# Merged per-sample weights built in plain fp32 from host-laid 27-row tiles on four row strips

## The edit

The host lays the task vectors and the bases of W1 and W2 into one array: strips of 27 rows (3 weight rows times 9), four strips on 128 partitions, each 128 columns wide, zeros in between. The kernel loads it in 18 sets of 640 columns through five buffers. For each set TensorE does up to 20 plain fp32 products of 27 rows, on the four row strips in turn, each with 3 x 32 columns of gate factors, into four banks; two halves of PSUM alternate. ScalarE evicts two of the four banks and VectorE the other two, in runs of 96 columns, so the weights lie in SBUF with the sample as the innermost index. The rounding, the low parts and the three-product split are gone. The copies into the staging tile now read one sample at a step of 32 elements; those of W1 for the first two samples move from ScalarE to GpSimd and come once the sets of W1 are evicted. The biases have a tile of their own. Cut to its core:

```diff
-FW = F + 5
+NJ = 3
+KM = NJ * (E + 1)
+ROWS = 2 * F
+NM = -(-ROWS // (4 * NJ))
+SETS = -(-NM // 5)
+W1_SETS = -(-F // (20 * NJ))
...
-        w1m = take(B * FW).rearrange("p (b f) -> p b f", b=B)
-        w2m = take(B * F).rearrange("p (b f) -> p b f", b=B)
-
-        tvc = sb("tvc", [P, 2, 1024], scope=early)
+        wm = take(NM * 4 * NJ * B).rearrange("p (n i a) -> p i n a", i=4, a=NJ * B)
+        wrow = arena[:, 0:NM * 4 * NJ * B].rearrange("p (f b) -> p f b", b=B)
+
+        tvc = sb("tvc", [P, 5, 5 * P], scope=early)
...
-        def merged_dst(w, c, s):
-
-            if w == 0:
-                return w1m[:, :, 0:F].rearrange("p b (j g) -> p g j b", j=8)[:, bass.ds(c * 8 + 2 * s, 2)]
-            v = w2m[:, :, :].rearrange("p b (k j g) -> p g k j b", k=4, j=8)
-            return v[:, bass.ds(c * 2 + s // 2, 1), 2 * (s % 2):2 * (s % 2) + 2].rearrange("p a k j b -> p (a k) j b")
+        def merged_out(s, i):
+
+            n = min(5, NM - 5 * s)
+            return wm[:, i, 5 * s:5 * s + n, :], bank[4 * (s % 2) + i][:, 0:n * NJ * B].rearrange("p (c a) -> p c a", c=n)
+
+        def merged_for(w, b):
+
+            return wrow[:, w * F:(w + 1) * F, bass.ds(b, 1)].rearrange("p f b -> p (f b)")
...
-            sp.wait_ge(S("tvc_zero"), 2)
-
-
-            for w, (tv, base) in enumerate((("tv_W1", "W1"), ("tv_W2", "W2"))):
-                tvr = ffn[tv].rearrange("e (j g) c -> (e j) (g c)", j=8)
-                bsr = ffn[base].rearrange("(j g) c -> j (g c)", j=8)
-
-                def load(n, r):
-
-                    for half in range(2):
-                        if not (is_known(n) and n == 0):
-
-                            sp.wait_ge(S("mg_low"), n * 8 + (4 * r + 2 * half - 6))
-                        at, cols = (n * 2 + (r - 8 * w)) * 1024 + 512 * half, slice(512 * half, 512 * half + 512)
-                        sp.dma_start(tvc[0:64, r, cols], tvr[:, bass.ds(at, 512)]).then_inc(S(f"tv_in{r}{half}"), 16)
-                        sp.dma_start(tvc[64:72, r, cols], bsr[:, bass.ds(at, 512)]).then_inc(S(f"tv_in{r}{half}"), 16)
-                if w == 0:
-                    load(0, 0)
-                    load(0, 1)
-                with sp.Fori(1 if w == 0 else 4, 4 if w == 0 else 8) as n:
-                    for r in range(2):
-                        load(n, r)
+
+            def load(n, r):
+
+                if not (is_known(n) and n == 0):
+                    sp.wait_ge(S("mg_mm"), n * 5 + (r - 4))
+                sp.dma_start(tvc[:, r, :], mrows[:, bass.ds((n * 5 + r) * 5 * P, 5 * P)]).then_inc(S(f"tv_in{r}"), 16)
+            for r in range(5):
+                load(0, r)
+            with sp.Fori(1, SETS // 5) as n:
+                for r in range(5):
+                    load(n, r)
+            for r in range(SETS % 5):
+                load(SETS // 5, r)
...
-            with pool.Fori(0, 8) as n:
-                for r in range(2):
-                    for s in range(4):
-                        pool.wait_ge(S("mg_high"), n * 8 + (4 * r + s + 1))
-                        pool.tensor_tensor(mg_low[:, s, :], tvc[:, r, s * 256:(s + 1) * 256],
-                                           mg_high[:, s, :].bitcast(F32), ALU.subtract).then_inc(S("mg_low"), 1)
-            pool.wait_ge(S("mg_act"), 32)
-            pool.wait_ge(S("mg_dve"), 32)
+            pool.wait_ge(S("mg_act"), W1_SETS)
+            pool.wait_ge(S("mg_dve"), W1_SETS)
+            for t in range(2):
+                pool.tensor_copy(wst[:, t, 0:F], merged_for(0, t)).then_inc(S("f_w1_first"), 1)
+            pool.wait_ge(S("mg_act"), SETS)
+            pool.wait_ge(S("mg_dve"), SETS)
 
             def stage_w(t, r):
                 reuse(pool, S("f_y"), t, 2)
-                pool.tensor_copy(wst[:, r, F:2 * F], w2m[:, bass.ds(t, 1), :].rearrange("p a f -> p (a f)")).then_inc(S("f_w2"), 1)
+                pool.tensor_copy(wst[:, r, F:2 * F], merged_for(1, t)).then_inc(S("f_w2"), 1)
             run_steps(pool, B, 0, stage_w, 2)
...
-            def merge(n, r):
-                for s in range(4):
-                    pe.wait_ge(S("mg_low"), n * 8 + (4 * r + s + 1))
-                    if not (is_known(n) and n == 0):
-
-                        pe.wait_ge(S("mg_act" if s % 2 == 0 else "mg_dve"), n * 4 + (2 * r + s // 2 - 3))
-                    for k in range(2):
-                        dst, at = bank[4 * r + s][:, k * 256:(k + 1) * 256], slice(k * P, (k + 1) * P)
-                        pe.matmul(dst, mg_high[:, s, at], gb_high[:, :], start=True, stop=False, skip_group_check=True)
-                        pe.matmul(dst, mg_high[:, s, at], gb_low[:, :], start=False, stop=False, skip_group_check=True)
-                        mm = pe.matmul(dst, mg_low[:, s, at], gb_high[:, :], start=False, stop=True, skip_group_check=True)
-                    mm.then_inc(S("mg_mm"), 1)
-            pe.wait_ge(S("bm_copied"), 1)
-            for r in range(2):
-                merge(0, r)
-            with pe.Fori(1, 8) as n:
-                for r in range(2):
-                    merge(n, r)
-            pe.wait_ge(S("mg_act"), 32)
-            pe.wait_ge(S("mg_dve"), 32)
+            def merge(n, r, h):
+                pe.wait_ge(S(f"tv_in{r}"), n * 16 + 16)
+                for c in range(min(5, NM - 5 * (5 * n + r))):
+                    for i in range(4):
+                        mm = pe.matmul(bank[4 * h + i][:, c * NJ * B:(c + 1) * NJ * B], tvc[32 * i:32 * i + KM, r, c * P:(c + 1) * P],
+                                       gblk[32 * i:32 * i + KM, :], start=True, stop=True, skip_group_check=True)
+                mm.then_inc(S("mg_mm"), 1)
+            for s in range(SETS):
+                if s == 1:
+                    pe.wait_ge(S("bm_copied"), 1)
+                if s >= 2:
+                    pe.wait_ge(S("mg_act"), s - 1)
+                    pe.wait_ge(S("mg_dve"), s - 1)
+                merge(s // 5, s % 5, s % 2)
...
                 if live(t, 0, B):
-                    pe.wait_ge(S("f_w1"), t + 1)
+                    if is_known(t) and t < 2:
+                        pe.wait_ge(S("f_w1_first"), t + 1)
+                    else:
+                        pe.wait_ge(S("f_w1"), t - 1)
...
-            for w in range(2):
-                with act.Fori(4 * w, 4 * w + 4) as n:
-                    for r in range(2):
-                        for s in (0, 2):
-                            act.wait_ge(S("mg_mm"), n * 8 + (4 * r + s + 1))
-                            act.copy(merged_dst(w, n * 2 + (r - 8 * w), s),
-                                     bank[4 * r + s].rearrange("p (g j b) -> p g j b", g=2, j=8)).then_inc(S("mg_act"), 1)
+            for s in range(SETS):
+                act.wait_ge(S("mg_mm"), s + 1)
+                for i in range(2):
+                    ins = act.copy(*merged_out(s, i))
+                ins.then_inc(S("mg_act"), 1)
...
+                    if not is_known(t) or t >= 2:
+                        reuse(act, S("f_mm"), t, 2)
+                        act.copy(wst[:, r, 0:F], merged_for(0, t)).then_inc(S("f_w1"), 1)
...
-            dve.tensor_tensor(gblk[0:72, :, :], gcol[:, :].unsqueeze(1).to_broadcast([72, 8, B]),
-                              C("jmask", 72).unsqueeze(2).to_broadcast([72, 8, B]), ALU.mult).then_inc(S("gblk_set"), 1)
-            dve.wait_ge(S("gblk_set"), 1)
-            dve.wait_ge(S("tvc_zero"), 2)
-            dve.tensor_copy(gb_high[:, :], gblk[:, :, :].rearrange("p j b -> p (j b)")).then_inc(S("gb_split"), 1)
-            dve.wait_ge(S("gb_split"), 1)
-            dve.tensor_tensor(gb_low[:, :], gblk[:, :, :].rearrange("p j b -> p (j b)"), gb_high[:, :].bitcast(F32), ALU.subtract).then_inc(S("gblk_ready"), 1)
+            dve.tensor_tensor(gblk[:, :].rearrange("p (j b) -> p j b", b=B), gcol[:, :].unsqueeze(1).to_broadcast([P, NJ, B]),
+                              C("jmask").unsqueeze(2).to_broadcast([P, NJ, B]), ALU.mult).then_inc(S("gblk_ready"), 1)
             dve.wait_ge(S("bm_mm"), 1)
-            dve.tensor_copy(w1m[:, :, F:F + 5].rearrange("p b k -> p k b"), bank[6][:, 0:5 * B].rearrange("p (k b) -> p k b", k=5)).then_inc(S("bm_copied"), 1)
-            def high(n, r, s):
-
-                if s % 2 == 0:
-                    dve.wait_ge(S(f"tv_in{r}{s // 2}"), n * 32 + 32)
-                if not (is_known(n) and n == 0 and r == 0):
-                    dve.wait_ge(S("mg_mm"), n * 8 + (4 * r + s - 3))
-                dve.tensor_copy(mg_high[:, s, :], tvc[:, r, s * 256:(s + 1) * 256]).then_inc(S("mg_high"), 1)
-
-            def take(w, n, r, s):
-
-                dve.wait_ge(S("mg_mm"), n * 8 + (4 * r + s + 1))
-                dve.tensor_copy(merged_dst(w, n * 2 + (r - 8 * w), s),
-                                bank[4 * r + s].rearrange("p (g j b) -> p g j b", g=2, j=8)).then_inc(S("mg_dve"), 1)
-
-            def merge(w, n, last=False):
-
-                for r in range(2):
-                    following = (n, 1) if r == 0 else (n + 1, 0)
```

(109 more changed lines are left out.)

## The computation

```python
# B, S, D, F, E = 32, 141, 128, 512, 8 here: the shapes come from the tensors
gh = jax.nn.relu(jnp.einsum('bsd,hd->bsh', x, gfc1_w) + gfc1_b)
g = (jnp.einsum('bsh,eh->bse', gh, gfc2_w) + gfc2_b).mean(axis=1)
W1m = W1 + jnp.einsum('be,efd->bfd', g, tv_W1)
b1m = b1 + g @ tv_b1
W2m = W2 + jnp.einsum('be,edf->bdf', g, tv_W2)
b2m = b2 + g @ tv_b2
...
h = jax.nn.relu(jnp.einsum('bsd,bfd->bsf', x, W1m) + b1m[:, None, :])
out = jnp.einsum('bsf,bdf->bsd', h, W2m) + b2m[:, None, :]
```

## Baseline

| what | value |
|---|---|
| median of three runs | 875.97 us |
| the profiled execution | 877.61 us, span 875.7 us |
| busy share of PE, VectorE (DVE), ScalarE (ACT), GpSimd (POOL) | 80%, 64%, 52%, 40% |
| 165 to 223 us (merge): PE, DVE, ACT, POOL busy | 54.51, 54.71, 36.77, 46.56 us of 58.00 |
| 223 to 286 us (per-sample layer): PE, DVE, ACT, POOL busy | 62.30, 31.89, 36.62, 19.27 us of 63.00 |
| granted TensorE clock in the two | 0.94 and 1.00 |
| DMA in the two | 72 and 0 GB/s |

### Its profile

How to read it: one execution, slowest core, us unless ns; L and a number is a source line. 1 busy time by engine, 2 the same in 40 slices (tenths; PEclk the granted TensorE clock), 3 DMA queues, 4 the chain that set the end, 5 groups by cost and what they waited for, 6 DMA issues and landing times.

```text
span 875.7 us, 17687 instructions
## 1 busy us (share of the span) xinstructions
PE 696.7 (80%) x5411; PEld 589.5 (67%) x5411; DVE 563.0 (64%) x1466; ACT 455.1 (52%) x1192; POOL 348.7 (40%) x568
## 2 busy tenths in 40 slices
PE   3878999899999688999998898474779776787720
PEld 2436986788899345888887777363668775677710
DVE  4944663799555784688987876563657655565514
ACT  5546446566655567677766665052346444444410
POOL 0210000388333351222454864885501454454542
PEclk9979999899999877899999989767889999988965
DMA  7100000032000999800000000001204555555528
GB/s 218 35 28 1 1 2 0 23 88 80 0 0 0 290 360 356 260 2 2 3 2 20 27 20 20 31 24 43 105 27 172 207 192 204 201 193 200 183 82 275
DMA packets 63421, 87.07 MB, mean 99 GB/s; under 512 B 8609, under 2 KB 48318, under 8 KB 63103
## 3 DMA queue, kind: packets, MB, share of 16 engines
q1 hardware_dynamic: 53791, 73.39, 25.4%
q0 software_dynamic: 5344, 10.80, 3.7%
q10 hardware_dynamic: 4224, 2.10, 0.8%
HBM read 24.70 MB, written 37.19 MB: 71 GB/s over the span
## 4 chain that ended last, share of the span: by engine, by line
PE 48%; issue 16%; DVE 14%; ACT 10%; another core or an unknown queue 4%; POOL 3%; DMA 2%; DVEq 1%; SPq 1%; POOLq 0%; ACTq 0%
PE ps L1105 3%; PE ps3b L1145 2%; PE ps3a L1132 2%; PE ps3a L1173 2%; PE ps3a L1175 2%; PE ps3b L1050 2%; PE ps3a L1050 2%; PE ps L1040 2%; PE ps3a L1040 2%; PE ps3a L1174 2%; DVE hT L676 1%; DVE h_f L1978 1%; PE ps L1173 1%; PE ps L1175 1%
## 5 line engine op out<-in xcount | busy, mean ns | idle before, releaser
L826 POOL DMA_INDIRECT rows_by_token<-yrow,homei x93 | 90.9, 977 | 120.6 <-DVE yrow L1996 96.5
L1444 ACT CAST h_hi<-h_f 128x384 fp32r<-128x384 f32 x86 | 44.1, 513 | 99.1 <-DVE h_f L1978 64.0
L708 POOL TENSOR_TENSOR mg_low<-tvc,mg_high 128x256 fp32r<-128x256 f32 x64 | 46.2, 742 | 55.4 <-DVE mg_high L1609 55.4
L1393 ACT ACTIVATE arena<-ps3a,arena 128x141 f32<-128x141 f32 x192 | 56.0, 390 | 12.3 <-DVE arena L1862 7.4
L1978 DVE TENSOR_TENSOR h_f<-ps,h_s 128x384 f32<-128x384 f32 x43 | 23.9, 557 | 59.1 <-remote 32.7
L2001 DVE TENSOR_TENSOR h_lo<-h_f,h_hi 128x384 fp32r<-128x384 f32 x86 | 48.1, 559 | 17.8 <-ACT h_hi L1444 11.0
L1838 DVE RECIPROCAL arena<-ps 128x141 f32<-128x141 f32 x32 | 33.3, 1042 | 32.6 <-PE ps L1108 24.4
L1862 DVE TENSOR_REDUCE arena<-ps3a 128x2 f32<-128x282 f32 x96 | 38.7, 443 | 11.8 <-PE ps3a L1132 10.1
L1375 ACT ACTIVATE arena<-ps,vec,cst 128x141 f32<-128x141 f32 x32 | 15.1, 471 | 56.6 <-PE ps L1123 45.4
L1173 PE MATMUL ps<-x_hi,wb 128*128 128x384 f32 x62 | 24.3, 392 | 23.1 <-DVE x_lo L1963 22.8
L796 POOL DMA_INDIRECT rows_by_expert<-xn,m_at x32 | 32.6, 1018 | 19.1 <-DVE xr L1804 11.2
(11 more groups left out here) (438 smaller groups left out, 2551.0 us busy)
## 6 DMA issues: line engine op xcount, KB each, us to landing
rows_by_expert<-zeros SPq DMA_DIRECT2D x1, 18915.0 KB, 58.8
wb<-wparts SPq DMA_DIRECT2D x31, 512.0 KB
wb<-wparts SPq DMA_DIRECT2D x31, 256.0 KB
xrow<-rows_by_expert SPq DMA_DIRECT2D x31, 195.0 KB
rows_by_token<-zeros SPq DMA_DIRECT2D x2, 2304.0 KB, 43.2
tvc<-in_L_ffn_tv_W_dram SPq DMA_DIRECT2D x32, 128.0 KB
ysum<-rows_by_token SPq DMA_DIRECT2D x10, 320.0 KB, 5.8
arena<-in_x_dram SPq DMA_DIRECT2D x2, 1024.0 KB, 7.8
```

Source lines behind the costliest of these rows:

```text
L708: pool.tensor_tensor(mg_low[:, s, :], tvc[:, r, s * 256:(s + 1) * 256], mg_high[:, s, :].bitcast(F32), ALU.subtract).then_inc(S("mg_low"), 1)
L826: pool.indirect_dma_start(yt[:, :], bass.IndirectOffsetOnAxis(ap=homei[:, q, s:s + 1], axis=0), yrow[:, q, s, :], None, oob_is_err=True).t ...
L1393: ins = act.activation(b_e[:, q, h, :], bank[2 + i][:, (h % 2) * N:(h % 2) * N + N], ACT.Exp, bias=b_nm[:, q, h:h + 1])
L1444: act.copy(h_hi[:, s, 0:n], h_f[:, s, 0:n]).then_inc(S("h_hi"), 1)
```

## A guess before measuring

The prediction took VectorE's rounding copies and evictions to pace the 57.7 us stretch before the per-sample layer, all on the path. Cutting it to about 26 us gave 876 - 32 + 2 = 846 us, between 838 and 860.

## Timing with the edit

Run time went down by 2.2%.

| what | before | after |
|---|---|---|
| median, 10 runs each, side by side | 871.5 us (867.72 to 877.5) | 852.41 us (848.52 to 858.25) |
| ratio | | 0.978, 95% interval 0.9747 to 0.9813 |
| the profiled execution, its span | 877.61, 875.7 us | 850.14, 848.2 us |
| bias copy to first per-sample product | 165.62 to 223.35: 57.7 us | 163.22 to 200.61: 37.4 us |
| from there to the next layer norm's first product | 223.35 to 286.63: 63.3 us | 200.61 to 265.70: 65.1 us |

The change saves 19.1 us by the medians. The two stretches give 20.3 us and take 1.8 us back, 18.5 us together, nearly the whole measured gain. The two profiled executions differ by 27.5 us; the other 9 us lie ahead of the merge (2.4 us) and behind the per-sample layer (6.6 us), in stages that the change hardly touches, and the execution profiled before was one of its slowest.

A forecast was written before the change was run, and what follows sets the result against it.

The forecast's parts named there:

- the 876 us that the sum started from: Whole kernel before the change: the time from which the forecast took 32 us and to which it added 2 us.
- The merge lies on the path: Gate's result to first per-sample product: all 57.7 us lie on the path, as the next stage awaits the last merged weight.
- Contiguous evictions, about 1.25 us a set on each engine: Merge: ScalarE and VectorE each spend about 1.25 us on two contiguous evictions; with hand-over a set is about 1.4 us.
- TensorE's 40 passes of a set take 0.8 to 1.2 us, beneath the evictions: Merge: TensorE's 40 passes a set take 0.8 to 1.2 us, hidden beneath evictions because two halves of PSUM alternate.
- the 26 us forecast: Merge after the change: 17 full sets are 24 us, start and end add 2 us; about 26 instead of 57.7 us.
- 2 us given back: Allowance of 2 us added to the time for strided per-sample weight copies and a colder TensorE clock.
- Strided copies of the weights cost 1.15 us and still fit: Per-sample layer: copies take 1.15 instead of 0.62 us; ScalarE needs about 1.8 of TensorE's 1.92 us per sample.

## Looking back

### Why the prediction was right in time and two thirds right in its gain

The forecast was 846 us, between 838 and 860, from 876 us; measured were 852.4 us against 871.5 us. The range held the time, but a gain of 30 us was forecast and 19.1 us came. That the time missed by only 6.4 us, where the gain missed by 10.9 us, is luck: beside the changed kernel the kernel before took 871.5 us, 4.5 us less than the 876 us that the sum started from.

The main cause of the gain is that the rounding, the low parts and the scattered evictions are gone: from the bias copy to the first per-sample product 57.7 us became 37.4 us. The main cause of the missing third is TensorE's clock: it fell to 0.50, which is 1.2 GHz, about 1 us into the merge, and stayed there to its end, though TensorE was busy for 36.1 of its 37.4 us.

- **The merge lies on the path.** Right. The 20.3 us that it lost, less 1.8 us given back in the next stage, are 18.5 us of the 19.1 us measured.
- **Contiguous evictions, about 1.25 us a set on each engine.** Right: two took 1.22 us on VectorE and 1.02 us on ScalarE. With three of five column blocks not multiplied, and every load and eviction kept, VectorE started on a set every 1.28 us, and the kernel took 839.6 us. The Trainium skill, page "TensorEngine Tiling (Array Packing)", section "PSUM Bottleneck", says that after a fourfold speedup by tiling the copy out of PSUM may become the limit; the traces agree where the passes are few (1.28 us a set, 1.22 us of it VectorE's two evictions) or the clock is full (1.38 us a set), and not in the changed kernel itself, where TensorE paced at 2.13 us a set.
- **TensorE's 40 passes of a set take 0.8 to 1.2 us, beneath the evictions.** This is the step that failed. Four strip passes start every 0.11 us at the full clock, about 1.1 us a set, as estimated; at half the clock it is 0.213 us and 2.13 us a set. So TensorE and not the eviction paced the merge, with VectorE idle for 0.91 us ahead of each set. Over 17 sets, 2.13 us instead of 1.4 us are 12.4 us; the merge took 11.4 us more than the 26 us forecast. The rows that the estimate came from were read at a clock of 1.00; the forecast allowed for a colder clock only within the 2 us given back, and not in these passes. With four products on all 128 rows filled in between gate and merge the clock was 1.00 throughout the merge in one execution, a set took 1.38 us and the merge 26.6 us, which is the sum that was forecast (a set of 1.4 us and 26 us); the whole kernel took 833.8 us there, beside 863.1 us for one execution of the kernel before on that chip, 29.3 us less.
- **Strided copies of the weights cost 1.15 us and still fit.** Right: 1.14 us on ScalarE and 1.13 us on GpSimd instead of 0.62 us, with TensorE still at 1.92 us a sample. ScalarE was busy for 1.6 us a sample, a little under the 1.8 us of the forecast. Nothing was lost to the strided copies.
- **2 us given back.** The size was right (65.1 us against 63.3 us for the per-sample layer), and of the two causes named it was the clock: the first eight passes took 2.0 us and the next eight 1.9 us, instead of 1.0 us each, before the clock came back.

Two things make the clock what it is here, as far as the runs show. It falls after a lull: in the thin stretch between gate and merge TensorE was busy for 1.36 of 2.80 us with small products, and filling that stretch prevented the fall; in another execution with the fill it held for 13 us of strip products and fell behind a pause of 0.63 us, the cause of which is open. Strip products are not needed for the fall: it came without any in the kernel before and in the kernel whose merge products all ran on 128 rows. And strip products do not bring it back: 36 us of them did not, nor did they with one product on all rows added to each set (clock 0.50 for 62 us, 875.5 us), while the same products made on all 128 rows had it at 1.00 after 6 us (one execution), and the per-sample layer's 128-row products after 4 us. The kernel before had such a lull and the same fall, but the clock came back some 4 us after its 128-row products began, and was at 0.50 for about 6 of the 57.7 us. The Trainium skill, page "TensorE: Matmul & The Clock Gate", section "What's actually happening", says that the default state is throttled and activity releases the throttle; here TensorE was busy on strips for 5.00 of every 5.00 us between 165 and 195 us, and the throttle was not released.

What stays open: how much the fill is worth as a rule. Four timed executions with it took 840.3 to 849.4 us, four without it on the same chip 849.3 to 853.0 us, and the intervals of the two ratios to the kernel before (0.9625 to 0.974 and 0.9736 to 0.9802) just touch; the merge lasted 26.6 us in one profiled execution and 32.7 us in the other. Whether the rows at work or the products made side by side on four strips keep the clock from rising was not separated.

### What to carry to other kernels

When dense products are replaced by products on row strips, price the passes at both clocks: ask whether the clock is high on entry, and whether the new products can bring it up. Read the granted clock of the stretch that a per-pass time comes from beside the time itself. A lull just ahead of a strip-tiled stage can cost the whole stage its clock, and a few products on all rows in that lull are a cheap thing to try: here they gave 5.2 us.

### What was not expected of the hardware

- TensorE busy without a break on 27-row strips stayed at 0.50 for 36 us; four passes of 96 columns, side by side on the four strips, then took 0.213 us, against 0.11 us at 1.00.
- At the full clock four strip passes of 96 columns took 0.11 us, as long as one pass of 96 columns on all 128 rows, and hardly less than the 0.12 us of four strip passes of 141 columns in the second attention: the columns did not set that pace.
- One 128-row product of 256 columns between strip products cost 1.4 us a set at half the clock, where 0.85 us had been estimated from its columns.
- A copy in SBUF that reads at a step of 32 elements takes 1.14 us on ScalarE and 1.13 us on GpSimd for 512 columns, against 0.62 us contiguous; in its size that is what the scattered write of 512 columns cost (1.15 us).
